# Expert results summed by accumulating indirect DMAs, and the routing work dealt out anew

### What is the reference?

```python
weights, indices = _gate(xt, gate_w)          # 4 of 16 experts for each token
combine = jnp.einsum('tk,tke->te', weights, jax.nn.one_hot(indices, E, dtype=weights.dtype))
h1 = jnp.einsum('td,eid->tei', xt, W1)        # 4096 tokens, 16 experts, 176 inner
h3 = jnp.einsum('td,eid->tei', xt, W3)
g = jax.nn.silu(h1) * h3 * combine[:, :, None]
y = jnp.einsum('tei,edi->td', g, W2)
z = jax.nn.silu(xt @ Ws1.T) * (xt @ Ws3.T) @ Ws2.T
return (y + z).reshape(shape)                 # the caller adds x
```

### What does the change do?

The four results of a token are no longer stored apart. Each tile's scatter adds into one of two DRAM sums in turn, waiting for the scatter two tiles earlier; the first sum starts as a copy of the layer's input, the second as the shared expert's result, and padding rows point at spare rows. The combine adds the two sums. In routing, the norm's last step and the shared result's way out of PSUM go to ScalarE, the split of the up weights goes from GpSimd to VectorE, `counts` is added by another instruction, and the table and padding rows are made there, ahead of `pair_stage`. TensorE's turns of a tile come one step later. TensorE reads two words a body, each made of six experts of four bits, and takes them apart with shifts.

```diff
-ROW_ID, ROW_WEIGHT, ROW_EXPERT, ROW = D, D + TOP, D + 2 * TOP, D + 3 * TOP
+ROW_ID, ROW_WEIGHT, ROW_EXPERT, ROW = D, D + 1, D + 1 + TOP, D + 1 + 2 * TOP
 REGION = TOKENS + P
 PAD_REGION = EXPERTS * REGION
-NOBODY = float(1 << 20)
 PAIR_TILES = 144
+UNITS = 8
+BODIES = PAIR_TILES // UNITS
+LAG = 3
+WORD = 6
...
-ROUTE_F32 = {"pair_id": JT * TOP, "expert_no": EXPERTS, "region_row": EXPERTS, "group_before": GROUPS * GROUPS, "expert_upto": EXPERTS * EXPERTS, "tile_no": 2}
+ROUTE_F32 = {"token_id": JT, "spare_row": 1, "expert_no": EXPERTS, "region_row": EXPERTS, "group_before": GROUPS * GROUPS, "expert_upto": EXPERTS * EXPERTS, "tile_no": 2, "packed": 2 * 2 * (BODIES + 1)}
...
-    pair_out = nc.dram_tensor("pair_out", (TOKENS * TOP, D), F32).ap()
-    base = nc.dram_tensor("base", (TOKENS, D), F32).ap()
+    sums = [nc.dram_tensor(f"sum{i}", (TOKENS + P, D), F32).ap() for i in range(2)]
...
+            def store_z(t):
+                sp.wait_ge(S["z_ready"], t + 1)
+                sp.dma_start(z_rows[t], z[:]).then_inc(S["z_stored"], 16)
...
+            sp.wait_ge(S["pads_ready"], 1)
+            sp.wait_ge(S["pad_zero"], 3)
+            for half in range(2):
+                for at in nc.values_load_multi_w_load_instructions(pad_at[0:1, half * 8:half * 8 + 8], engines=[mybir.EngineType.SP], min_val=0, max_val=PAD_REGION - P,
+                                                                   skip_runtime_bounds_check_because="an expert has at most all tokens, and its region holds a tile more")[1]:
+                    sp.dma_start(rows[bass.ds(at, P), :], pad[:]).then_inc(S["pads_in"], 16)
+            sp.dma_start(rows[PAD_REGION:PAD_REGION + P, :], pad[:]).then_inc(S["pads_in"], 16)
+            for i in range(2):
+                sp.dma_start(sums[i][TOKENS:TOKENS + P, :], pad[:, 0:D]).then_inc(S["pads_in"], 16)
+            store_z(NT - 1)
+            sp.wait_ge(S["pads_in"], (EXPERTS + 3) * 16)
+            sp.wait_ge(S["z_stored"], NT * 16)
+            sp.wait_ge(S["x_copied"], 16)
...
+            def tile_table():
+                dst = head_ps[0]
+                words = 2 * (BODIES + 1)
+                packed = route_const(numbers, "packed")
+                pe.wait_ge(S["table_ready"], 1)
+                for q in range(2):
+                    for c in range(2):
+                        cols = P if c == 0 else PAIR_TILES - P
+                        pe.matmul(dst[:, q * PAIR_TILES + c * P:q * PAIR_TILES + c * P + cols], table[:, q, c:c + 1].broadcast_to([P, P]), ident[:, 0:cols], start=True, stop=True)
+                for c in range(2):
+                    mm = pe.matmul(dst[:, 2 * PAIR_TILES:2 * PAIR_TILES + words], table[:, 0, c:c + 1].broadcast_to([P, P]), packed[:, c * words:(c + 1) * words], start=(c == 0), stop=(c == 1))
+                mm.then_inc(S["table_ps_ready"], 1)
...
+            def normalise(t):
+                act.wait_ge(S["moments_ready"], t + 1)
+                if t >= 2:
+                    act.wait_ge(S[f"sent{t % 2}"], t // 2 * JT * TOP * 16)
+                for j in range(JT):
+                    last = act.activation(row[t % 2][:, j, 0:D], x_in[t % 2][:, j, :], ACT.Identity, bias=shift[:, j:j + 1], scale=rstd[:, j:j + 1])
+                last.then_inc(S["xn_ready"], 1)
+            def shared_out(t):
+                act.wait_ge(S["down_done"], SHARED_CHUNKS * (t + 1))
+                if t > 0:
+                    act.wait_ge(S["z_stored"], 16 * t)
+                act.activation(z[:], y_ps[:], ACT.Copy).then_inc(S["z_ready"], 1)
+            act.dma_start(sums[0][0:TOKENS, :], x2).then_inc(S["x_copied"], 16)
...
+            pool.memset(pad[:], 0.0).then_inc(S["pad_zero"], 1)
+            pool.wait_ge(S["pad_zero"], 1)
+            pool.memset(pad[:, ROW_EXPERT:ROW], -1.0).then_inc(S["pad_zero"], 1)
             for n in range(SHARED_CHUNKS):
-                split(n)
+                _, raw, hi, lo = piece(n)
+                pool.wait_ge(S["w_hi_done"], n + 1)
+                pool.tensor_tensor(lo, raw, hi.bitcast(F32), ALU.subtract).then_inc(S["shared_lo_done"], 1)
             for s in range(NT):
                 pool.wait_ge(S["slot_ready"], s + 1)
                 for j in range(JT):
                     for k in range(TOP):
                         pool.indirect_dma_start(rows, bass.IndirectOffsetOnAxis(ap=slot[s % 2][:, j * TOP + k:j * TOP + k + 1], axis=0), row[s % 2][:, j, :], None).then_inc(S[f"sent{s % 2}"], 16)
-                for n in range(SHARED_CHUNKS + 3 * s, SHARED_CHUNKS + 3 * s + 3):
-                    split(n)
...
-                if t >= 2:
-                    dve.wait_ge(S[f"sent{t % 2}"], t // 2 * JT * TOP * 16)
-                for j in range(JT):
-                    last = dve.tensor_scalar(row[t % 2][:, j, 0:D], x[:, j, :], mean_var[:, j, 0:1], rstd[:, j:j + 1], ALU.subtract, ALU.mult)
-                last.then_inc(S["xn_ready"], 1)
+                dve.scalar_tensor_tensor(shift[:], mean_var[:, :, 0], -1.0, rstd[:], ALU.mult, ALU.mult).then_inc(S["moments_ready"], 1)
...
-                dve.tensor_tensor(counts[(t + 1) % 2][:], counts[t % 2][:], tile_load[:], ALU.add).then_inc(S["load_ready"], 1)
+                dve.scalar_tensor_tensor(counts[(t + 1) % 2][:], tile_load[:], 1.0, counts[t % 2][:], ALU.mult, ALU.add).then_inc(S["load_ready"], 1)
...
-            def add_shared(t):
-                dve.wait_ge(S["down_done"], SHARED_CHUNKS * (t + 1))
-                dve.tensor_tensor(x_in[t % 3][:], y_ps[:], x_in[t % 3][:], ALU.add).then_inc(S["base_ready"], 1)
+            def split(n):
+                _, raw, hi, lo = piece(n)
+                dve.wait_ge(S["w_hi_done"], n + 1)
+                dve.tensor_tensor(lo, raw, hi.bitcast(F32), ALU.subtract).then_inc(S["up_lo_done"], 1)
...
+            def take_tiles():
+                dve.wait_ge(S["table_ps_ready"], 1)
+                dve.tensor_copy(tile_words[:], head_ps[0][0:1, 2 * PAIR_TILES:2 * PAIR_TILES + 2 * (BODIES + 1)])
+                dve.tensor_copy(tile_row[:], head_ps[0][0:1, PAIR_TILES:2 * PAIR_TILES])
+                dve.tensor_copy(tile_expert[:], head_ps[0][:, 0:PAIR_TILES]).then_inc(S["tiles_ready"], 1)
...
-            def values(ap):
-                return nc.values_load_multi_w_load_instructions(ap, engines=[mybir.EngineType.PE], min_val=0, max_val=EXPERTS - 1,
-                                                                skip_runtime_bounds_check_because="the table's experts are clamped to the last one")[1]
             def run(base, begin, end, count):
                 wait = waiter(pe, base)
-                first = base * UNITS - DOWN
-                if isinstance(base, int):
-                    low, high = max(first, 0), min(base * UNITS + count, PAIR_TILES)
-                    expert = dict(zip(range(low - base * UNITS, high - base * UNITS), values(tile_i[0:1, 0, low:high])))
-                else:
-                    expert = dict(zip(range(-DOWN, UNITS), values(tile_i[0:1, 0, bass.ds(first, UNITS + DOWN)])))
+                at = slice(2 * base, 2 * base + 2) if isinstance(base, int) else bass.ds(base * 2, 2)
+                words = nc.values_load_multi_w_load_instructions(tile_words[0:1, at], engines=[mybir.EngineType.PE], min_val=0, max_val=(1 << 4 * WORD) - 1,
+                                                                 skip_runtime_bounds_check_because="a word is made of six experts of four bits")[1]
+                def expert(u):
+                    n = u + LAG
+                    return (words[n // WORD] >> 4 * (n % WORD)) & (EXPERTS - 1)
...
+                ring_wait(pool, sent, base, u - 2)
                 pool.sem_inc(S["pool_held4"], 1)
-                pool.indirect_dma_start(pair_out, bass.IndirectOffsetOnAxis(ap=pair_at[:, u % UNITS:u % UNITS + 1], axis=0), y[u % RING], None,
-                                        bounds_check=TOKENS * TOP - 1, oob_is_err=False).then_inc(sent[u % RING], 16)
+                pool.indirect_dma_start(sums[u % 2], bass.IndirectOffsetOnAxis(ap=pair_at[:, u % UNITS:u % UNITS + 1], axis=0), y[u % RING], None,
+                                        compute_op=ALU.add).then_inc(sent[u % RING], 16)
...
-                for n, at in enumerate((ROW_WEIGHT, ROW_ID)):
-                    last = dve.scalar_tensor_tensor(found[:, n * TOP:(n + 1) * TOP], r[:, ROW_EXPERT:ROW_EXPERT + TOP], expert, r[:, at:at + TOP], ALU.is_equal, ALU.mult,
-                                                    accum_out=pair[u % RING][:, n:n + 1])
-                last.then_inc(S["found_step"], 1)
-                wait("found_step", u)
+                dve.scalar_tensor_tensor(found[u % RING][:], r[:, ROW_EXPERT:ROW_EXPERT + TOP], expert, r[:, ROW_WEIGHT:ROW_WEIGHT + TOP], ALU.is_equal, ALU.mult,
+                                         accum_out=pair[u % RING][:])
                 ring_wait(dve, sent, base, u - UNITS)
                 dve.sem_inc(S["dve_held4"], 1)
```

(117 more changed lines are left out.)

166 lines of the change are left out of this document (69 added, 97 removed).

### Where does the old version spend its time?

How to read it: one execution, slowest core, us unless ns; L and a number is a source line. 1 busy time by engine, 2 the same in 40 slices (tenths; PEclk the granted TensorE clock), 3 DMA queues, 4 the chain that set the end, 5 groups by cost and what they waited for, 6 DMA issues and landing times. The chain is left out here.

```text
span 2088.1 us, 51277 instructions
## 1 busy us (share of the span) xinstructions
PE 1624.8 (78%) x15289; PEld 1288.0 (62%) x15290; DVE 1530.2 (73%) x5697; ACT 1097.7 (53%) x3108; POOL 1063.6 (51%) x1717
## 2 busy tenths in 40 slices
PE   6698888988989758888888888567773688888830
PEld 4476766766767645555555555356662688878730
DVE  3679887887888757777777777478884667767645
ACT  2576766766766537667677666312221445445420
POOL 0555655655566436666666666447664234333320
PEclk9899989998999969999999999667886799999975
DMA  6000010001000110000000000214434333333358
GB/s 181 26 12 12 32 42 13 32 12 43 32 12 24 38 33 28 28 30 28 30 30 30 30 30 28 87 48 161 160 117 157 99 95 106 95 106 99 102 202 298
DMA packets 100002, 144.21 MB, mean 69 GB/s; under 512 B 13019, under 2 KB 81247, under 8 KB 99649
## 3 DMA queue, kind: packets, MB, share of 16 engines
q1 hardware_dynamic: 83104, 95.60, 15.0%
q0 software_dynamic: 14592, 38.56, 5.3%
q10 hardware_dynamic: 2176, 8.39, 1.0%
HBM read 84.86 MB, written 59.74 MB: 69 GB/s over the span
## 5 line engine op out<-in xcount | busy, mean ns | idle before, releaser
L1944 POOL TENSOR_SCALAR_AFFINE_SELECT probs<-probs 128x254 f32<-128x254 f32 (+1 forms) x1024 | 324.8, 353 | 227.3 <-ACT probs L1902 225.0
L2010 DVE CUSTOM_DVE_ANT_0 banded<-s_q,band_sb 128x192 f32<-128x192 f32 x1024 | 304.8, 354 | 118.5 <-PE s_q L1788 118.4
L756 POOL DMA_INDIRECT pair_out<-ring,pair_at x144 | 141.6, 984 | 240.1 <-ACT ring L729 233.6
L1440 ACT ACTIVATE prob<-s_ps,shift 128x64 f32<-128x64 f32 x512 | 152.5, 324 | 204.6 <-DVE shift L1534 204.6
L1902 ACT ACTIVATE probs<-s_k 128x384 f32<-128x384 f32 x512 | 223.2, 488 | 67.1 <-PE s_k L1793 58.4
L1459 POOL TENSOR_TENSOR prob_n<-prob,row_sum 128x512 f32<-128x512 f32 x64 | 69.0, 1077 | 208.9 <-DVE row_sum L1539 208.9
L1788 PE MATMUL s_q<-qk 32*128 32x192 f32 x1024 | 121.3, 313 | 68.4 <-DVE q L2016 49.3
L371 POOL DMA_INDIRECT pair_rows<-row,slot x128 | 125.4, 980 | 90.2 <-DVE slot L468 53.5
L1788 PEld LDWEIGHTS s_q<-qk 32*128 32x128 f32 x1024 | 78.9, 186 | 137.5 <-DVE row_max L2010 85.3
L1366 PE MATMUL u_ps<-prob_t,kv_tok 64*64 64x64 f32 x2048 | 93.3, 234 | 59.4 <-issue 29.3
L1898 ACT ACTIVATE qk<-qk_ps,one_row_sb 128x512 fp32r<-128x512 f32 x128 | 88.0, 687 | 90.1 <-PE qk_ps L1750 90.0
(11 more groups left out here) (270 smaller groups left out, 5589.4 us busy)
## 6 DMA issues: line engine op xcount, KB each, us to landing
ring<-pair_rows SPq DMA_DIRECT2D x144, 134.0 KB
x_in<-x SPq DMA_DIRECT2D x16, 512.0 KB, 4.4
four<-pair_out SPq DMA_DIRECT2D x8, 1024.0 KB, 7.4
four<-pair_out ACTq DMA_DIRECT2D x8, 1024.0 KB, 8.2
w_stage<-w_experts SPq DMA_DIRECT2D x16, 352.0 KB, 5.6
x_res<-x SPq DMA_DIRECT2D x8, 512.0 KB, 3.8
x<-x_sb SPq DMA_DIRECT2D x8, 512.0 KB, 2.9
xn<-xn_sb SPq DMA_DIRECT2D x8, 512.0 KB, 2.9
```

The source lines that it names most:

```text
L756: pool.indirect_dma_start(pair_out, bass.IndirectOffsetOnAxis(ap=pair_at[:, u % UNITS:u % UNITS + 1], axis=0), y[u % RING], None, bounds_c ...
L1440: last = act.activation(prob[u % 2][:, c], s_ps[:, c], ACT.Exp, scale=ATT_SCALE, bias=shift[u % 2][:, b:b + 1], accum_out=row_sum[u % 2][: ...
L1944: last = pool.affine_select(part, part, [[0, 2], [step, count]], ALU.is_ge, zero, base=least, channel_multiplier=-step)
L2010: last = dve.tensor_tensor_reduce(banded[h % 2][:, c], s_ps[h % 2][:, c], mask_in[:, c], scale=1.0, scalar=MASKED, op0=ALU.add, op1=ALU.ma ...
```

### How fast was the old version?

| | |
|---|---|
| median of 3 runs | 2089.79 us (2087.41 to 2090.68) |
| the profiled execution | 2089.71 us, its span 2088.1 us |
| granted clock of TensorE, mean | 0.903 |
| busy: TensorE, VectorE, ScalarE, GpSimd | 78%, 73%, 53%, 51% |
| routing, 8 tiles | about 1352 to 1589 us |
| table, padding, down weights | 1597 to 1629 us |
| loop over 144 tiles | 1629 to 2007 us |
| combine | 2010 to 2088 us |
| DMA share and rate at 2000 to 2050 us | 0.80, 303 GB/s |

### What was expected?

The prediction took routing, setup, tile loop and combine as four stretches on one path. Their savings, 25 + 12 + 30 + 36 = 103 us, less 10 given back, led to 1996 us, range 1950 to 2060.

### Faster or slower?

Run time went down by 2.5%.

The changed kernel takes 2034.31 us (median of 4 runs, 2032.94 to 2047.06) beside 2090.12 us for the kernel before on the same chip. The ratio is 0.9747, with a 95% interval of 0.9712 to 0.9781: 2.5% or about 53 us faster (the two medians lie 55.8 us apart). The profiled execution took 2047.06 us, and its span is 2045.2 us.

The account below looks back on a forecast made before the run.

Parts of the forecast that it names:

- Routing, the step that failed: Routing: TensorE's 44.3 us wait for `counts` would shrink by over half, about 25 us less.
- part of 10 us: 10 us given back from the sum, for the edge of the send wait and the 4 MB copy opening routing.
- The form of the addition: Routing: another form for the addition of `counts`, with the splits moved to VectorE, together about 25 us less.
- Setup: Setup: the table and 17 padding stores, 8.89 us of them ahead of the weight loads, go under routing; about 12 us less.
- The tile loop: Tile loop: two words loaded instead of eleven values save 1.8 of 3.1 us in each of 17 bodies, about 30 us.
- the send wait: Tile loop: each send waits for the one two tiles earlier; 4.3 us allowed, landing estimated at 3.5 to 4.5 us.
- The fall to 2140 us that was feared: Tile loop: if sends land after 7 us, 3.5 us a tile, kernel about 2140 us; chance of slower 0.14.
- The combine: Combine: 12 MB moved instead of 24, no load waiting for a store; 78 us become about 42, 36 us less.

### Why the forecast of faster held, and why only half of it came

**Main cause.** The kernel became 2.5% faster for two reasons. The combine moves 12.58 MB where it moved 25.17 and took 33.4 us in place of 78.0, with the DMA engines busy 0.90 of it before and 0.95 after. And the gap between the bodies of the tile loop went from 3.1 to 0.6 us, because TensorE loads two packed words there instead of eleven table values; with the eleven loads alone put back, the loop grew from 352.1 to 390.9 us and the kernel to 2080.28 us. The first reason is read from the profiles, the second was tried. Routing gave 33.5 us back.

**Direction and range.** The forecast was 1996 us, with 1950 to 2060. Measured were 2034.31 us. Forecast were 94 us less than before, and about 53 came. The direction held because the combine and the loop outweighed routing, whose term had the wrong sign; that the time fell into a range of 110 us does not bear that term out.

**Routing, the step that failed.** The forecast took 25 us off, as TensorE had waited 44.3 us for the addition of `counts`, and the new form with the splits moved away would end that. It put all of this wait down to an addition that stretches. But the eight additions took 24.1 us in all, 22.7 more than at the 0.17 us of one with no split beside it, and TensorE waited 8.2 us for the second tile's although that one took 0.18. The rest of the wait was the chain ahead of the addition. The wait did fall, from 41.3 to 6.7 us over the seven tile periods, but other waits grew from 17.2 to 44.5 us, and TensorE worked 161.0 us in place of 139.4 for the same 760 matmuls. Routing took 289.0 us in place of 255.5. Three things were not in the sum, or too small in it:

- *Moving the norm to ScalarE and TensorE's turns behind the third hidden chunk was counted as relief only.* The turns' new place puts the low part, the logits and the choice in one row, with a wait of 2.6 us ahead of the logits; the norm on ScalarE stands behind a tanh that waits over 8 us for TensorE. With both put back where the kernel before had them, the seven periods took 183.2 us in place of 212.7, and the kernel 2002.76 us. With the norm alone back they took 202.7 us and the kernel 2018.5. So the norm gave 10.0 us and the turns, put back after it, 19.5. Most of that is not idle time: TensorE's busy time for the same matmuls was 161.0 us against 140.4. In the changed kernel TensorE worked 91 us while the granted clock stood near 0.50, the 1.2 GHz level, against 55 us with both put back and 53 in the kernel before. In the tile looked at two such stretches stand, one behind a wait of 4.3 us for the low part of the gated values, where matmuls took 0.41 and 0.63 us in place of 0.29 and 0.39, and one of 9.5 us behind the 2.6 us wait ahead of the logits. The first wait is as long in the kernel with both put back; what sets how long the clock stays low was not found.
- *The copy that opens routing*, 4 MB of the layer's input into the first sum, was given part of 10 us. It held back the first weights from 4.6 to 16.4 us of waiting; issued after the first tile's logits, the first tile took 29.6 us in place of 37.4.
- *The table moved under routing* is not free. TensorE waits 6.9 us for it ahead of its last two down products, which then run at the low clock (0.41 us a matmul), and the last shared result is stored behind them and the padding rows. The end of routing grew from 27.1 to 38.9 us. This was read from the trace and not tried alone.

**The form of the addition.** The forecast let it share the credit. In the kernel before, the new form alone gave a ratio of 1.0002, and the addition still took up to 5.50 us, to the end of GpSimd's splits. The Trainium skill, "SBUF — State Buffer", section "SBUF: two separate sides", says that a VectorE operation with two SBUF inputs and a GpSimd operation that reads SBUF exclude each other, and that the one that starts first holds the ports for its whole instruction. By the first half of that rule both forms stall alike, as both have two SBUF inputs, and the trace agrees. The second half is not what the rows show: the addition starts 0.5 us ahead of the first of three splits and still lasts to the end of the third. With the splits back on GpSimd in the changed kernel, a comparison of two SBUF inputs, which starts just behind them, took up to 3.33 us in place of 0.22, and the kernel 2042.15 us.

**Setup.** With the table and the padding stores moved out of it, forecast were 12 us less, measured 9.0 less in its own stretch, and more than that paid at the end of routing. The padding stores had not stood ahead of all weight loads: four of the sixteen were issued before them.

**The tile loop.** Forecast 30 us less, measured 30.8, as a net of two, so the close match is partly luck. The words were sized at 1.8 us in each of 17 bodies and gave 2.3, 38.8 us in all; the rest of the loop's changes took 2 to 8 us back, by which of two profiles of the kernel before is taken. One part of this is the send wait. The landing was estimated at 3.5 to 4.5 us and measured 3.8, but a send started 4.6 to 4.7 us after the earlier one to its sum, so the pair of tiles took that and not 4.3 us. With four sums in turn, so that a send waits only for the one four tiles earlier, the loop took 344.8 us, 7 less (that kernel adds only two of its sums in the combine). The fall to 2140 us that was feared needed a landing after 7 us; the longest took 5.2.

**The combine.** Forecast 36 us less at the old rate, measured 44.6. Half the bytes at the stretch's old mean rate of 323 GB/s would take 39 us (an estimate from that rate); the rate rose to 377 GB/s, which is the rest. No load waits for a store any more, and a partition's rows now lie side by side in DRAM; which of the two raised the rate was not tried.

**What stays open.** Why the clock stays low for longer in one order of TensorE's work than in another, and what the turns alone are worth, were not found. The tail of routing was not taken apart. And the loop of the kernel before took 382.9 us in one profile and 388.7 in another with only the form of `counts` changed, so what the sends cost rests on the four sums alone.

### What carries over to other kernels?

Before work is moved to a less busy engine, find what stands ahead of it in that engine's order: here an idle ScalarE sat in a wait of over 8 us, and work queued behind it reached TensorE late. When TensorE's order of work changes, add up its busy time beside its waits: here the waits of seven tiles fell by 7.3 us and the same matmuls took 21.6 us longer, as more of them ran at the low clock. And register loads at the head of a loop body are worth packing: with eleven TensorE stood 3.1 us between bodies, with two 0.6.

### What did the runs show of the hardware?

- An accumulating scatter of 128 rows to DRAM landed 3.8 us after its issue; its instruction took 1.56 us on GpSimd, and a plain one 0.98. In the loop 144 such sends took 20736 packets and 46.5% of the time of the 16 DMA engines, where the plain ones took 6912 packets and 13.3%, for 18.9 and 16.8 MB (the plain ones leave out the padding rows). The rows of the DMA queue of GpSimd in the loop, before and after:

```profile
q0 software_dynamic: 6912, 16.79, 13.3%
```

```profile
q0 software_dynamic: 20736, 18.88, 46.5%
```

- The Trainium skill, "DMA: Bandwidth & Descriptors", section "Rules for kernel authors", says that an accumulating DMA reads its destination and writes it later, and that one has to wait for the earlier DMA's semaphore. The larger share above fits the extra read but does not single it out; no run here left the wait out.
- A VectorE addition of two inputs from SBUF, 0.17 us alone, took up to 5.50 us beside three splits on GpSimd and ended with the last of them.
- Over the seven routing tiles TensorE's busy time times its granted clock was 113 to 115 us in four orders of the same 760 matmuls, while the busy time itself went from 139 to 161 us. In one of these orders the clock fell at the end of a row of 128x16 matmuls, with no wait ahead of them.
- A 4 MB copy from DRAM to DRAM, issued first, held back the first 384 KB load by 12 us (ScalarE waited 16.4 us for it in place of 4.6), though it was on another queue.
